# A kernel with Newton-Schulz fast weights: the second polynomial's linear term moves from TensorE to VectorE, the gradients' squares from VectorE to ScalarE, with new orders on all engines

### Which function is being tuned?

```python
def newtonschulz5(G, steps=2):
    a, b, c = (3.4445, -4.775, 2.0315)
    X = G.astype(jnp.bfloat16)
    X = X / (jnp.linalg.norm(X, axis=(1, 2), keepdims=True) + 1e-07)
    for _ in range(steps):
        A = X @ X.transpose(0, 2, 1)
        Bm = b * A + c * (A @ A)
        X = a * X + Bm @ X
    return X

def step(carry, inp):
    w0_, w1_, w2_ = carry
    ...
    w1g = newtonschulz5(jnp.einsum('bch,bcd->bhd', hidden * lr1i, vi))
    w0g = newtonschulz5(jnp.einsum('bcd,bch->bdh', ki * lr0i, dgba))
    w2g = newtonschulz5(jnp.einsum('bcd,bch->bdh', ki * lr2i, dhbm))
    w1_ = w1_ + w1g
    ...
    w1_ = w1_ / (jnp.linalg.norm(w1_, axis=1, keepdims=True) + 1e-05) * w1n
    ...
    oi = silu(qi @ w0_) * (qi @ w2_) @ w1_
    return ((w0_, w1_, w2_), oi)
```

### What does the change do?

In the second polynomial TensorE no longer adds BETA times the Gram matrix. VectorE adds it as it takes the result out of PSUM (`quartic`), where ScalarE took it out before (`evict_b2`). The factor UNSCALE moves from that eviction into the update, which VectorE does as before. The squares of the gradients, a product on VectorE before, become an activation on ScalarE. `first_norms`, done once, is called from `row_sums`. The first polynomial is as before. All four order tables are new; they are cut here to their beginnings.

```diff
 PE_ORDER = (
-    ("poly", 1, 1, 0), ("gram", 1, 1, 2), ("poly", 1, 1, 1), ("turn_z", 1, 2, 1), ("x2t", 1, 1, 0), ("gates", 0, 0),
-    ("gram2", 1, 1, 0), ("x2", 1, 1, 0, 0), ("poly", 1, 1, 2), ("x2t", 1, 1, 1), ("poly2", 1, 1, 0),
-    ("x2", 1, 1, 1, 0), ("gram2", 1, 1, 1), ("output", 1, 2, 1), ("hidden_back", 0, 0), ("x2t", 1, 1, 2),
-    ("poly2", 1, 1, 1), ("last", 1, 1, 0), ("x2", 1, 1, 2, 0), ("gram2", 1, 1, 2), ("last", 1, 1, 1),
...
+    ("x2t", 1, 1, 0), ("x2", 1, 1, 0, 1), ("gates", 0, 0), ("x2t", 1, 1, 1), ("gram2", 1, 1, 0), ("x2", 1, 1, 1, 1),
+    ("hidden_back", 0, 0), ("turn_z", 1, 2, 0), ("gram2", 1, 1, 1), ("poly2", 1, 1, 0), ("output", 1, 2, 0),
+    ("poly2", 1, 1, 1), ("x2t", 1, 1, 2), ("last", 1, 1, 0), ("x2", 1, 1, 2, 1), ("gram2", 1, 1, 2),
+    ("last", 1, 1, 1), ("turn_o", 0, 2, 0), ("back", 0, 1, 2, 1), ("grads_0", 0, 0), ("grads_1", 0, 0),
+    ("grads_2", 0, 0), ("poly2", 1, 1, 2), ("grads_3", 0, 0), ("turn", 0, 0, 0, 1), ("project", 0, 2, 0),
...
 ACT_ORDER = (
-    ("w", 0, 1, 1), ("x2t", 1, 1, 0), ("z_keep", 1, 2, 1), ("gate", 0, 0), ("a2", 1, 1, 0), ("x2", 1, 1, 0, 0),
-    ("x2t", 1, 1, 1), ("b2", 1, 1, 0), ("a2", 1, 1, 1), ("x2", 1, 1, 1, 0), ("output", 1, 2, 1), ("x2t", 1, 1, 2),
-    ("b2", 1, 1, 1), ("x2", 1, 1, 2, 0), ("a2", 1, 1, 2), ("square", 1, 1, 0), ("o_keep", 0, 2, 0),
...
+    ("square", 0, 1, 2), ("xt", 1, 1, 2, 1), ("w", 0, 1, 0), ("l_keep", 0, 3, 1), ("o_scale", 0, 2),
+    ("read", 1, 2, 0), ("w", 0, 1, 1), ("x2t", 1, 1, 0), ("x2", 1, 1, 0, 1), ("gate", 0, 0), ("x2t", 1, 1, 1),
+    ("a2", 1, 1, 0), ("z_keep", 1, 2, 0), ("a2", 1, 1, 1), ("x2", 1, 1, 1, 1), ("output", 1, 2, 0), ("x2t", 1, 1, 2),
+    ("x2", 1, 1, 2, 1), ("a2", 1, 1, 2), ("square", 1, 1, 0), ("w", 0, 1, 2, 1), ("o_keep", 0, 2, 0),
+    ("square", 1, 1, 1), ("x", 0, 0, 0), ("squares", 0, 0, 0), ("x", 0, 0, 1), ("x", 0, 0, 2), ("squares", 0, 0, 1),
...
 DVE_ORDER = (
-    ("b", 1, 1, 1), ("place", 1, 4), ("factors", 0, 1, 2), ("gate", 0, 0), ("b", 1, 1, 2), ("slope", 0, 0),
-    ("token_hid", 0, 0), ("slope_2", 0, 0), ("rows_x", 1, 3), ("both", 0, 0), ("token_dhb", 0, 0), ("token_dg", 0, 0),
-    ("update", 1, 1, 0), ("update", 1, 1, 1), ("pick", 0, 3), ("row_norms", 1, 1, 0), ("row_norms", 1, 1, 1),
-    ("squares", 0, 0, 0), ("squares", 0, 0, 1), ("squares", 0, 0, 2), ("factors", 1, 1, 0), ("gate_x", 0, 2, 0),
-    ("row_sums", 0, 0), ("renorm", 1, 1, 0), ("totals", 0, 0), ("factors", 1, 1, 1), ("update", 1, 1, 2),
-    ("norms", 0, 0), ("renorm", 1, 1, 1), ("spread", 0, 0), ("row_norms", 1, 1, 2), ("a", 0, 0, 0), ("a", 0, 0, 1),
-    ("read", 0, 1, 0), ("b", 0, 0, 0), ("norm_x", 0, 2), ("a", 0, 0, 2), ("b", 0, 0, 1), ("place", 0, 3),
-    ("factors", 1, 1, 2), ("gate", 1, 0), ("b", 0, 0, 2), ("slope", 1, 0), ("token_hid", 1, 0), ("slope_2", 1, 0),
-    ("rows_x", 0, 2), ("both", 1, 0), ("token_dhb", 1, 0), ("token_dg", 1, 0), ("update", 0, 0, 0),
-    ("update", 0, 0, 1), ("pick", 1, 3), ("row_norms", 0, 0, 0), ("row_norms", 0, 0, 1), ("squares", 1, 0, 0),
...
+    ("gate", 0, 0), ("rows_x", 1, 3), ("token_hid", 0, 0), ("slope", 0, 0), ("b2", 1, 1, 0), ("slope_2", 0, 0),
+    ("b2", 1, 1, 1), ("both", 0, 0), ("update", 1, 1, 0), ("token_dg", 0, 0), ("token_dhb", 0, 0),
+    ("update", 1, 1, 1), ("row_norms", 1, 1, 0), ("pick", 0, 3), ("row_norms", 1, 1, 1), ("factors", 1, 1, 0),
+    ("b2", 1, 1, 2), ("renorm", 1, 1, 0), ("factors", 1, 1, 1), ("gate_x", 0, 2, 0), ("row_sums", 0, 0),
+    ("renorm", 1, 1, 1), ("totals", 0, 0), ("update", 1, 1, 2), ("norms", 0, 0), ("norm_x", 0, 2), ("spread", 0, 0),
+    ("row_norms", 1, 1, 2), ("a", 0, 0, 0), ("a", 0, 0, 1), ("a", 0, 0, 2), ("b", 0, 0, 0), ("b", 0, 0, 1),
+    ("place", 0, 3), ("factors", 1, 1, 2), ("read", 0, 1, 0), ("b", 0, 0, 2), ("gate", 1, 0), ("rows_x", 0, 2),
+    ("token_hid", 1, 0), ("slope", 1, 0), ("b2", 0, 0, 0), ("slope_2", 1, 0), ("b2", 0, 0, 1), ("both", 1, 0),
+    ("update", 0, 0, 0), ("token_dg", 1, 0), ("token_dhb", 1, 0), ("update", 0, 0, 1), ("row_norms", 0, 0, 0),
...
 POOL_ORDER = (
-    ("send", 0, 0, 0), ("row_root", 0, 1, 2), ("count", 1, 4), ("rate", 0, 0), ("root_x", 1, 3), ("renorm", 0, 1),
-    ("aim", 1, 4), ("send", 0, 0, 1), ("row_root", 1, 1, 0), ("row_root", 1, 1, 1), ("send", 0, 0, 2), ("root", 0, 0),
...
+    ("root", 1, 1), ("send", 0, 0, 0), ("root_o", 0, 2), ("rate", 0, 0), ("row_root", 0, 1, 2), ("root_x", 1, 3),
+    ("renorm", 0, 1), ("aim", 1, 4), ("send", 0, 0, 1), ("row_root", 1, 1, 0), ("count", 0, 3), ("row_root", 1, 1, 1),
...
@@ -870,17 +870,14 @@
                     mm = pe.matmul(bank(x, m)[:, q, :], XT[:, x, m, q, :], XT[:, x, m, q, :], start=True, stop=True)
                 mm.then_inc(ap_[x].sem, 1)
 
-            def polynomial(a, x, m):
+            def poly(x, it, m):
+                pe.wait_ge(ad[x].sem, ad[x].at(it, m + 1))
                 dst = bank(x, m)
                 pe.matmul(flat(dst), gamma_l[:, :], flat(gamma_r[:, :, :]), start=True, stop=False)
-                pe.matmul(flat(dst), beta_i[:, :], flat(a[:, x, m, :, :]), start=False, stop=False)
+                pe.matmul(flat(dst), beta_i[:, :], flat(A[:, x, m, :, :]), start=False, stop=False)
                 for q in range(Q):
-                    mm = pe.matmul(dst[:, q, :], a[:, x, m, q, :], a[:, x, m, q, :], start=False, stop=(q == Q - 1))
-                return mm
-
-            def poly(x, it, m):
-                pe.wait_ge(ad[x].sem, ad[x].at(it, m + 1))
-                polynomial(A, x, m).then_inc(bp[x].sem, 1)
+                    mm = pe.matmul(dst[:, q, :], A[:, x, m, q, :], A[:, x, m, q, :], start=False, stop=(q == Q - 1))
+                mm.then_inc(bp[x].sem, 1)
 
             def x2t(x, it, m):
                 pe.wait_ge(bd[x].sem, bd[x].at(it, m + 1))
@@ -903,7 +900,11 @@
 
             def poly2(x, it, m):
                 pe.wait_ge(a2d[x].sem, a2d[x].at(it, m + 1))
-                polynomial(A2, x, m).then_inc(b2p[x].sem, 1)
+                dst = bank(x, m)
+                pe.matmul(flat(dst), gamma_l[:, :], flat(gamma_r[:, :, :]), start=True, stop=False)
+                for q in range(Q):
+                    mm = pe.matmul(dst[:, q, :], A2[:, x, m, q, :], A2[:, x, m, q, :], start=False, stop=(q == Q - 1))
+                mm.then_inc(b2p[x].sem, 1)
 
             def last(x, it, m):
                 pe.wait_ge(b2d[x].sem, b2d[x].at(it, m + 1))
@@ -1033,9 +1034,9 @@
                 act.wait_ge(a2p[x].sem, a2p[x].at(it, m + 1))
                 copy(flat(A2[:, x, m, :, :]), flat(bank(x, m)), a2d[x], ALPHA)
 
-            def evict_b2(x, it, m):
-                act.wait_ge(b2p[x].sem, b2p[x].at(it, m + 1))
-                copy(flat(B2[:, x, m, :, :]), flat(bank(x, m)), b2d[x], UNSCALE)
+            def squares(x, it, m):
+                act.wait_ge(xd[x].sem, xd[x].at(it, m + 1))
+                act.activation(flat(sq[:, x, m, :, :]), flat(X[:, x, m, :, :]), ACT.Square).then_inc(sqd[x].sem, 1)
 
             def square(x, it, m):
                 act.wait_ge(wud[x].sem, wud[x].at(it, m + 1))
@@ -1114,7 +1115,7 @@
             in_order(ACT_ORDER, {
                 "o_square": o_square, "o_scale": o_scale, "o_keep": o_keep, "h_keep": h_keep, "l_keep": l_keep,
                 "gate": sigmoid_gate, "x": evict_x, "xt": evict_xt, "x2t": evict_x2t, "x2": evict_x2, "a2": evict_a2,
-                "b2": evict_b2, "square": square, "w": evict_w, "read": sigmoid_q, "z_keep": z_keep, "output": output})
+                "squares": squares, "square": square, "w": evict_w, "read": sigmoid_q, "z_keep": z_keep, "output": output})
 
         @block.vector
         def _(v):
@@ -1173,15 +1174,11 @@
                 if it == 0 and x:
                     first_tables()
 
-            def squares(x, it, m):
-                v.wait_ge(xd[x].sem, xd[x].at(it, m + 1))
-                v.tensor_tensor(sq[:, x, m, :, :], X[:, x, m, :, :], X[:, x, m, :, :], ALU.mult).then_inc(sqd[x].sem, 1)
-                if tile_of(x, it) == 0 and m == LOTS - 1:
-                    first_norms()
-
             def row_sums(x, it):
                 v.wait_ge(rsp[x].sem, rsp[x].at(it, 1))
                 v.tensor_copy(rowsq[:, x, :], prod[:, x, 2, 0:M]).then_inc(rsc[x].sem, 1)
+                if tile_of(x, it) == 0:
+                    first_norms()
 
             def totals(x, it):
                 v.wait_ge(totp[x].sem, totp[x].at(it, 1))
@@ -1211,9 +1208,15 @@
                 v.scalar_tensor_tensor(out=Bm[:, x, m, :, :], in0=bank(x, m), scalar=UNSCALE, in1=bcast(r, x, m),
                                        op0=ALU.mult, op1=ALU.mult).then_inc(bd[x].sem, 1)
 
+            def quartic(x, it, m):
+                v.wait_ge(b2p[x].sem, b2p[x].at(it, m + 1))
+                v.scalar_tensor_tensor(out=B2[:, x, m, :, :], in0=A2[:, x, m, :, :], scalar=BETA, in1=bank(x, m),
+                                       op0=ALU.mult, op1=ALU.add).then_inc(b2d[x].sem, 1)
+
             def update(x, it, m):
```

(52 more changed lines are left out.)

### Where does the old version spend its time?

The page is one execution under the profiler, slowest core; times in us unless marked ns, Lnnn a source line. Parts: engine busy times, 40 slices in busy tenths (PEclk is TensorE's granted clock), DMA queues, the critical chain, the costliest instruction groups (busy, mean ns, idle before and its releaser), DMA issues. The chain is left out here.

```text
span 1534.5 us, 43457 instructions
## 1 busy us (share of the span) xinstructions
PE 1433.0 (93%) x12127; PEld 940.6 (61%) x12127; DVE 1225.6 (80%) x4331; ACT 1028.2 (67%) x2316; POOL 811.8 (53%) x996
## 2 busy tenths in 40 slices
PE   7995799999999999999853999999999999999995
PEld 4663577777777777777632555555555555556774
DVE  4763689999999999999845887777777777775998
ACT  4774588888888888888722666666666676762221
POOL 1333234788888888888784343434444344442333
PEclk9997799999999999999956999999999999999998
DMA  3775345465665633333225667666676666525995
GB/s 124 254 237 195 120 139 182 149 189 185 208 189 179 191 122 101 99 110 109 92 99 161 193 199 210 207 201 200 203 213 193 202 197 211 169 62 136 265 265 132
DMA packets 264978, 264.33 MB, mean 172 GB/s; under 512 B 87467, under 2 KB 236312, under 8 KB 264752
## 3 DMA queue, kind: packets, MB, share of 16 engines
q1 hardware_dynamic: 204464, 176.51, 39.4%
q0 software_dynamic: 19968, 51.16, 9.1%
q10 hardware_dynamic: 40320, 33.96, 8.6%
HBM read 142.70 MB, written 122.98 MB: 173 GB/s over the span
## 5 line engine op out<-in xcount | busy, mean ns | idle before, releaser
L1777 POOL DMA_INDIRECT scratch_y<-eo,goes x224 | 225.2, 1006 | 338.0 <-ACT eo L1871 294.4
L1802 PE MATMUL e_psGU<-wexp,e_xT 128*64 x896 | 290.5, 467 | 0.2 <-issue 0.2
L1804 PE MATMUL e_psGU<-e_up,e_xT 128*64 128x352 f32 x896 | 290.5, 467 | 0.0
L1409 POOL DMA_INDIRECT scratch_buf<-rows,dest x180 | 189.0, 1050 | 48.4 <-issue 39.1
L1892 ACT ACTIVATE e_up<-wexp 128x704 f32 x224 | 177.0, 790 | 25.0 <-POOLq L1767 19.7
L1802 PEld LDWEIGHTS e_psGU<-wexp,e_xT 128*64 128x64 f32 x896 | 113.7, 137 | 121.9 <-issue 121.9
L2012 DVE COPY e_down<-wexp 128x512 f32 x224 | 93.9, 419 | 93.3 <-PE e_psD L1827 91.5
L1871 ACT ACTIVATE eo<-e_psD 128x256 f32<-128x256 f32 x224 | 85.5, 384 | 86.8 <-issue 46.8
L1419 POOL TENSOR_TENSOR f_wnr<-f_wss,f_half 128x4 f32<-128x4 f32 x96 | 99.1, 1042 | 54.6 <-DVE f_wss L1220 53.2
L1860 ACT ACTIVATE e_sgm<-e_psGU 128x176 f32<-128x176 f32 x224 | 71.1, 318 | 78.1 <-PE e_psGU L1804 60.0
L1821 PE MATMUL e_psD<-wexp,e_hT 112*64 x448 | 115.2, 379 | 1.6 <-DVE e_hT L1967 1.6
(11 more groups left out here) (346 smaller groups left out, 4290.2 us busy)
## 6 DMA issues: line engine op xcount, KB each, us to landing
e_xg<-scratch_buf ACTq DMA_DIRECT2D x436, 66.0 KB
scratch_y<-f_blank SPq DMA_DIRECT2D x64, 384.0 KB
c_g<-scratch_y SPq DMA_DIRECT2D x64, 384.0 KB, 7.9
scratch_qkvT<-q_tT SPq DMA_DIRECT2D x16, 768.0 KB, 5.1
wexp<-in_wgT SPq DMA_DIRECT2D x64, 176.0 KB
wexp<-in_wuT SPq DMA_DIRECT2D x64, 176.0 KB
scratch_buf<-f_blank SPq DMA_DIRECT2D x65, 132.0 KB, 1.9
scratch_kv<-q_y SPq DMA_DIRECT2D x16, 512.0 KB, 2.8
```

The costliest lines, as they stand in the source:

```text
L1409: pool.indirect_dma_start(out=T["buf"], out_offset=bass.IndirectOffsetOnAxis(dest[:, i, k:k + 1], 0), in_=rows[:, i % RR, :], in_offset=No ...
L1777: pool.indirect_dma_start(out=T["y"], out_offset=bass.IndirectOffsetOnAxis(goes[:, n:n + 1], 0), in_=eo[:, n % OB, :], in_offset=None, bou ...
L1802: pe.matmul(psGU[0:RT, n % 2, 0:2 * F], xT[:, n % 4, k, 0:RT], ring[:, bass.ds(at[n] + k * 2 * F, 2 * F)], start=(k == 0), stop=(k == KD - 1))
L1804: mm = pe.matmul(psGU[RT:P, n % 2, 0:2 * F], xT[:, n % 4, k, RT:P], up2[:, n % 2, k * 2 * F:(k + 1) * 2 * F], start=(k == 0), stop=(k == K ...
```

### How fast was the old version?

| | before |
|---|---|
| time, median of 3 runs | 1538.94 us |
| the profiled execution's own time | 1536.27 us |
| its span in the profile | 1534.5 us |
| TensorE (PE) busy over the span | 1433.0 us, 93% |
| VectorE (DVE) | 1225.6 us, 80% |
| ScalarE (ACT) | 1028.2 us, 67% |
| GpSimd (POOL) | 811.8 us, 53% |
| mean granted TensorE clock | 0.964 of full speed |

### Faster or slower?

The edit cost 1.7% of the run time.

The kernel got slower: 1565.00 us (median of 8 runs, 1563.62 to 1566.64) against 1538.56 us before (8 runs). The ratio is 1.0174, 95% interval 1.0163 to 1.0185, or +26.4 us.

The account below looks back on a forecast made before the run. The prediction took TensorE and VectorE as both near their limit, with VectorE becoming the limit: +8 us over 28 steady tiles, 3 us off in the first tiles, sum +5 us, about 1544 us, range 1527 to 1558.

Parts of the forecast that it names:

- TensorE loses 0.66 us a tile: Second polynomial: three identity products of 0.22 us leave TensorE in each tile; 21 us over 32 tiles if TensorE stayed the limit.
- TensorE's busy share of 99.80%: Recurrence: TensorE busy 99.80 us of 100 at full granted clock, taken as near its limit.
- VectorE gets 0.79 us a tile more: VectorE, each tile: loses three squares of 0.420 us, gains three additions out of PSUM assumed at 0.684 us.
- a tile was taken as 18.75 us: Recurrence: tile length from counts of VectorE's stages, about 10.7 tiles in 200 us.
- VectorE's wait before the update: VectorE: 1.2 us in 10.7 tiles, counted in the about 0.5 us a tile of idle time that is free.
- So VectorE becomes the limit, and a tile gets longer by about 0.3 us.: Steady tiles: VectorE's added work exceeds its free idle time of about 0.5 us a tile; +8 us over 28 tiles.
- The outcome that the prediction weighed on the other side: Steady tiles: additions fill VectorE's waits, tile 0.3 us less, 1529 us; chance 0.31 for faster by over 0.2%.
- ScalarE trades an eviction of 512 elements for a square of 512: nothing.: ScalarE: the second polynomial's eviction goes, the gradients' square comes; no change in time.
- The start was to gain 3 us.: First tiles, while the pipeline fills: 3 us taken off for TensorE's shorter work.
- The update keeps its length.: VectorE's update: both forms take 0.68 us, so no change.

### Why was the prediction wrong?

The kernel went from 1538.56 to 1565.00 us, ratio 1.0174. The prediction said slower, with 1544 us and a range to 1558 us: the direction held, the size was a fifth of the real one, and the mechanism was the wrong one. So the direction was luck; slower had a chance of 0.50 in it.

**The main cause.** Most of the loss goes away when two loads are relieved that stand around TensorE's row sums: ScalarE's squares of the gradients, which stand in line between the last eviction of a gradient and the row sums, and VectorE's fuller schedule. With two of the three squares left out, the kernel took 1554.15 us, 10.9 us less. With VectorE's sums of squared weights halved on top (0.8 us a tile, about what the change had added to VectorE), it took 1548.17 us, in all 16.8 us less of the 26.4 us lost.

That is what relieving the two is worth, and not quite the price of the move. With two squares left out ScalarE is busy 14.9 us a tile; it was 16.0 us in the changed kernel and 16.4 us in the kernel before. No run took as much work from ScalarE at another place, so that it is the squares' place and not ScalarE's work as such is argued from the waits below. When the two squares went back to VectorE instead, with its sums halved to make room, the start (first to sixth gate activation) fell from 102.0 to 97.4 us, but the steady tile stayed (19.48 us) and the time was 1563.87 us: TensorE waited for VectorE instead.

The other 10 us remain with both loads relieved and with TensorE's product gone. About 6 of them lie between the first and the last gate activation, nearly all in the steady tile (19.13 us against 18.90, 26 times), and so in TensorE's other waits. About 4 lie ahead of the first gate activation and behind the last; the first comes anywhere from 150.3 to 153.1 us in the traces of all these kernels, so a part of the 4 need not be the change's. The new orders are the candidate for the rest, but this isn't shown: the new orders with the old work took 1621.77 us and the new work in the old orders 1728.84 us, since a few entries placed by hand cost more than the whole change. That part is open.

**TensorE loses 0.66 us a tile, and its gain isn't used.** The size of the product holds. With the product alone left out of the kernel before, 18.90 us a tile became 18.52, and the time 1528.36 us: 0.38 us a tile was to be had, not 0.66. There VectorE's waits for TensorE had gone and its busy share was 96.59%, which fits the prediction's view of VectorE as the next limit in the old orders; no run took work from VectorE there to show it. TensorE's busy share of 99.80% had been read as an engine near its limit. It can hide waits: a matmul's record, whose end the profile models, runs 0.17 us past the point where the next can start (0.39 us long, 0.22 us from start to start), so short gaps don't show. The Trainium skill (Perfetto Trace Analysis, Identifying the Most-Contended Engine) says that the busy share of matmuls is not a good measure of how close a kernel is to roofline, since pipelined matmuls look smaller in the trace. That the share misleads agrees with this trace; the direction doesn't, as a record here looks longer than its turn, 0.39 against 0.22 us.

**VectorE gets 0.79 us a tile more.** Right: its busy share went from 94.40% of 18.90 us to 95.49% of 19.45 us (188.80 and 190.98 us of 200), which is 17.84 and 18.57 us, 0.73 us more. The addition took 671 ns where 684 was assumed. Two smaller readings were off: a tile was taken as 18.75 us and is 18.90 us, and VectorE's wait before the update was taken as 1.2 us in 200, which leaves out the updates that read their old weights from another buffer; all updates together had 1.9 us.

**"So VectorE becomes the limit, and a tile gets longer by about 0.3 us."** This step failed. With 0.8 us a tile less work on VectorE the changed kernel took 1564.79 us, no less. With 0.66 us more a tile on TensorE it took 1586.05 us, and the tile grew by 0.65 us, the whole of it. What fits both is a tile that is set by a path which passes through TensorE, leaves it for ScalarE or VectorE, and returns; one engine's load shortens it only where that engine ends the wait last. VectorE's load counted only once two squares were out of the way: then the same 0.8 us gave 0.16 us a tile. The measured growth was 0.55 us a tile. As TensorE had 0.66 us less to do in it, its waits, with those that its records hide, grew by 1.21 us a tile. The outcome that the prediction weighed on the other side, additions that fill VectorE's waits and a tile 0.3 us shorter, didn't come either.

**"ScalarE trades an eviction of 512 elements for a square of 512: nothing."** This step failed too, and by the runs it weighs most: 10.9 us went with two of the three squares. In length the trade is even (eviction 0.60 us, square 0.62 us). In place it is not. The evictions of the second polynomial stood where TensorE mostly had other work; these are the rows of the kernel before, 450 to 650 us, of the evictions and of the weight loads that waited for them:

```profile
L1010 ACT ACTIVATE f_B<-prod 128x512 bf16<-128x512 f32 x33 | 19.7, 597 | 1.9
PEld prod L912 <- ACT f_B L1010: 2.1, 11, 0.2
```

The squares stand right behind the eviction of the last gradient, with the row sums waiting for them:

```profile
L1039 ACT ACTIVATE f_sq<-f_X x96: 619/622/632, 156.5 to 768.5; 128x512 bf16<-128x512 bf16 x96
its engine sat idle before it (us, times) until:
who waited for it (us, times):
  PE prod L854: 14.0, 32
```

Every one of the 32 tiles has TensorE wait for a square (in this answer on the squares' line: who waited, us, times). Before, VectorE made the squares at 0.42 us each, and ScalarE's evictions of the turned gradients didn't stand behind them.

**The start was to gain 3 us.** It lost 11 us (91.2 to 102.3 us for the five intervals from the first to the sixth gate activation). That while the pipeline fills there is less of another tile's work to hide a wait behind is argued, not measured. The granted clock fell to half (1.2 GHz) three times between 185 and 230 us, 6.8 us of TensorE's time, which it didn't before. With two squares left out the start was 94.2 us and the clock stayed full. The squares aren't the only way to such a start, though: with the old work in the new orders, squares on VectorE, it was 101.8 us and the clock fell as well. With idle products in TensorE's waits the clock stayed full at an unchanged time (1565.19 us), so thinner work is what let it fall. The Trainium skill puts it as "the default state is throttled, and activity releases the throttle" (TensorE: Matmul & The Clock Gate, Part 1: The HAM clock gate). The trace agrees: the clock fell behind a stretch in which TensorE was busy 7.44 of 10 us, and came back to full within the stretch from 190 to 195 us, in which TensorE was busy all the time. How the 11 us divide into clock and waits isn't separated.

**The update keeps its length.** Right: 681 ns before, 677 ns after.

### What carries over to other kernels?

Where every engine is over 80% busy and each works in a fixed order, don't add up loads: follow the path that leaves the busiest engine and comes back, and ask of each moved operation what stands waiting right behind it. A trade that is even in length can lengthen that path; here squares of 0.62 us came in place of evictions of 0.60 us, TensorE waited for one in each of the 32 tiles, and leaving out two of three brought 10.9 us. Price a removal by leaving the operation out of the old kernel (here 0.38 of 0.66 us a tile), and price an engine's load by taking work from it: no effect alone doesn't mean no effect once the neighbour is relieved.

### What did the runs show of the hardware?

A square on ScalarE from and to on-chip bf16 of 128 by 512 takes 622 ns, no less than the eviction of fp32 from PSUM (597 ns), whereas on VectorE the bf16 product takes 420 ns and operations with an fp32 operand or PSUM 671 to 688 ns. So moving the squares to ScalarE gave up an operation that VectorE does cheaply, and the addition it got in return is one of its dear ones. TensorE's granted clock fell to half between 185 and 186 us, behind 10 us in which TensorE was busy 7.44 us; in the kernel before, at 9.30 us, it didn't. With two of the squares back on VectorE it was busy 7.55 us of the same 10 us and the clock stayed full there, and fell after 200 us (0.83 from 200 to 210 us).
